# Attention over a graph: the sums of one chunk in five as 16-bit products of a high and a low part

## What was changed

Of each tile's five chunks the third takes another way to its sums. ScalarE, in place of widening its one-hots, writes a 16-bit high part of all 505 weighted values per partition, divided by LO; VectorE writes the 16-bit low part, what the high part times LO leaves, a step later; TensorE multiplies the 16-bit one-hots, kept in a buffer of their own, by both parts at once, 202 columns, in five products that come one step later than the chunk's sums came before. High and low sums lie in two parts of the same PSUM bank. Once a tile, ScalarE copies the high sums too, and GpSimd adds them to the low ones. The scales of values, exponentials and counts are shifted to fit 16 bits. The two parts live in buffers (`aT`) of the stage before, whose rows of ones ScalarE writes again at the end of the attention.

```diff
+SPLIT = (2,)
+    def low_part(X, e):
+        v.wait_ge(k.w_hi.sem, k.w_hi.at(X, nth(e)))
+        v.scalar_tensor_tensor(w_parts[:, :, 0, :], w_parts[:, :, 1, :], -LO, wv[e % 2][:], ALU.mult,
+                               ALU.add).then_inc(k.w_lo.sem, 1)
...
     def vector_step(X, c, first=False, chunks=CP):
+        for x, e in lagged(X, c, 4, first, chunks):
+            if is_split(e):
+                low_part(x, e)
         for x, e in lagged(X, c, 2, first, chunks):
             score(x, e)
...
     def denominate(X, b):
...
+        pool.tensor_tensor(sums[b][:], sums[b][:], high_sums, ALU.add).then_inc(k.w_added.sem, 1)
...
     def total(X, e):
+        if is_split(e):
+            pe.wait_ge(k.w_lo.sem, k.w_lo.at(X, nth(e)))
+            pe.wait_ge(k.hot.sem, k.hot.at(X, e))
+            for g in range(CHUNK):
+                t = pe.matmul(pr[:, 0:2 * P].rearrange("p (w n) -> p w n", w=2)[:, :, 0:AV],
+                              hs_of(e)[:, g].rearrange("p a t -> p (a t)"), w_parts[:, g, :, :],
+                              start=False, stop=True, skip_group_check=True)
+            t.then_inc(k.summed.sem, 1)
+            return
...
     def tensor_step(X, c, first=False, chunks=CP):
...
+        for x, e in lagged(X, c, 4, first, chunks):
+            if is_split(e):
+                total(x, e)
         for x, e in lagged(X, c, 3, first, chunks):
-            total(x, e)
+            if not is_split(e):
+                total(x, e)
...
+    def high_part(X, e):
+        a.wait_ge(k.weighted.sem, k.weighted.at(X, e))
...
+        a.activation(w_parts[:, :, 1, :], wv[e % 2][:], ACT.Copy, scale=1.0 / LO).then_inc(k.w_hi.sem, 1)
...
     def widen(X, e):
+        if is_split(e):
+            a.wait_ge(k.wide.sem, k.wide.at(X, e - 1))
+            a.sem_inc(k.wide.sem, 1)
+            return
...
     def copy_sums(X, e):
...
+        a.activation(high_sums, pr[:, P:P + AV], ACT.Copy, scale=LO)
         a.activation(sums[b][:], pr[:, 0:AV], ACT.Copy).then_inc(k.totalled.sem, 1)
...
         for x, e in lagged(X, c, 2, first, chunks):
             exponent(x, e)
+        for x, e in lagged(X, c, 3, first, chunks):
+            if is_split(e):
+                high_part(x, e)
         for x, e in lagged(X, c, 1, first, chunks):
             evacuate(x, e)
             widen(x, e)
...
     def scalar():
...
+        a.wait_ge(k.degreed.sem, k.degreed.at(PAIRS - 1, last_tiles - 1))
+        for i in range(2):
+            a.activation(k.aT[i][D:D + 1, :].rearrange("o (j p) -> o j p", p=P), under(k.ones[D:D + 1, :], RING), ACT.Copy)
```

More of the change, by code:

```diff
@@ L1 @@
+import math
 from contextlib import ExitStack
@@ L56 @@
 CLIP = 10.0
+SPLIT = (2,)
+BY_W = 2.0 * LO
 FULLEST = 255.5
@@ L94, in at, with __init__ @@
         return X * self.per + (e + 1 + self.base)
+class BeatAgain(Beat):
+    def __init__(self, k, old, n, per):
+        self.sem, self.base, self.per = old.sem, n, per
+        k.sigs.append(self)
 class Kernel:
@@ L607, in units @@
         v.reciprocal(per_unit[:], unit[:]).then_inc(k.q_per.sem, 1)
-        v.tensor_tensor(k.score_unit[:], unit[:, 0:1], unit[:, 1:2], ALU.mult).then_inc(k.q_per.sem, 1)
-        v.tensor_copy(k.v_unit[:], unit[:, 2:3])
+        v.scalar_tensor_tensor(k.score_unit[:], unit[:, 0:1], TOP, unit[:, 1:2], ALU.mult, ALU.mult).then_inc(k.q_per.sem, 1)
+        v.tensor_scalar(k.v_unit[:], unit[:, 2:3], TOP, None, ALU.mult)
         v.wait_ge(k.q_per.sem, k.q_per.at(2))
@@ L1118, in attention_signals @@
     k.added = k.sig("added")
+    k.w_hi, k.w_lo, k.w_added = (BeatAgain(k, old, GROUPS, n) for old, n in (
+        (k.bt, 2 * len(SPLIT)), (k.val, 2 * len(SPLIT)), (k.prod, 2)))
     k.row_out, k.col_out = ([Beat(k, f"at_{x}{b}", n) for b in range(2)] for x, n in (("row_out", 16 * CHUNKS + 16), ("col_out", 16)))
@@ L1139, in attention_and_adjacency @@
     hs = [k.buf(ctx, f"hs{i}", [P, CHUNK, P // 2, 2], BF16) for i in range(2)]
-    hs_wide = [k.buf(ctx, f"hs_wide{i}", [P, CHUNK, P], F32) for i in range(HOMES)]
+    hs_wide = [None if i in SPLIT else k.buf(ctx, f"hs_wide{i}", [P, CHUNK, P], F32) for i in range(HOMES)]
+    hs_kept = {c: k.buf(ctx, f"hs_kept{c}", [P, CHUNK, P // 2, 2], BF16) for c in range(CP) if c % CHUNKS in SPLIT}
+    w_parts = k.aT[0][:, 0:CHUNK * AV].bitcast(F16).rearrange("p (g w n) -> p g w n", g=CHUNK, w=2)
+    high_sums = k.aT[1][:, 0:AV]
+    log_by = k.buf(ctx, "log_by", [P, 1], F32)
     hd = [k.buf(ctx, f"hd{i}", [P, CHUNK, HIGH_D, LOW_D // 2, 2], BF16) for i in range(2)]
@@ L1211, in sync_step, with is_split, nth, hs_of @@
                 store_turned(x, e // CHUNKS)
+    def is_split(e):
+        return e % CHUNKS in SPLIT
+    def nth(e):
+        return (e // CHUNKS) * len(SPLIT) + SPLIT.index(e % CHUNKS)
+    def hs_of(e):
+        return hs_kept[e] if is_split(e) else hs[e % 2]
+    def low_part(X, e):
+        v.wait_ge(k.w_hi.sem, k.w_hi.at(X, nth(e)))
+        v.scalar_tensor_tensor(w_parts[:, :, 0, :], w_parts[:, :, 1, :], -LO, wv[e % 2][:], ALU.mult,
+                               ALU.add).then_inc(k.w_lo.sem, 1)
     def score(X, e):
@@ L1267, in one_hots @@
         v.wait_ge(k.wide.sem, k.wide.at(X, e - 2))
+        if is_split(e):
+            v.wait_ge(k.summed.sem, k.summed.at(X, e - CP))
         row_of = [P, CHUNK, P // 2, 2]
-        v.tensor_tensor(hs[i][:], k.count1[:].rearrange("p (a t) -> p a t", t=2).unsqueeze(1).to_broadcast(row_of),
+        v.tensor_tensor(hs_of(e)[:], k.count1[:].rearrange("p (a t) -> p a t", t=2).unsqueeze(1).to_broadcast(row_of),
                         ss[b][:, 0, g, :].unsqueeze(2).to_broadcast(row_of), ALU.is_equal).then_inc(k.hot.sem, 1)
@@ L1311, in denominate @@
         k.settle(pool)
-        pool.tensor_scalar(rden[b][:], sums[b][:, D:D + HEADS], EPS_ATT, None, ALU.add).then_inc(k.denom.sem, 1)
+        pool.tensor_tensor(sums[b][:], sums[b][:], high_sums, ALU.add).then_inc(k.w_added.sem, 1)
+        pool.wait_ge(k.w_added.sem, k.w_added.at(X, b))
+        k.settle(pool)
+        pool.tensor_scalar(rden[b][:], sums[b][:, D:D + HEADS], BY_W * EPS_ATT, None, ALU.add).then_inc(k.denom.sem, 1)
         k.settle(pool)
@@ L1373, in total @@
             t = pe.matmul(pr[:, 0:AV], hs_wide[e % HOMES][:, g, :], wv[i][:, g, :],
-                          start=g0 + g == 0, stop=g0 + g == GROUPS - 1)
+                          start=g0 + g == 0, stop=True, skip_group_check=True)
         t.then_inc(k.summed.sem, 1)
@@ L1384, in build @@
                 pe.wait_ge(k.out_c.sem, k.out_c.at(X, u - 2))
-            of, to = hs[i][:, g].rearrange("p a t -> p (a t)"), hd[i][:, g].rearrange("p a b t -> p (a b t)")
+            of, to = hs_of(e)[:, g].rearrange("p a t -> p (a t)"), hd[i][:, g].rearrange("p a b t -> p (a b t)")
             pe.matmul(pc[u % 2][:, part * P:(part + 1) * P], of, to, start=True,
@@ L1410, in exponent @@
         a.wait_ge(k.clipped.sem, k.clipped.at(X, e))
-        a.wait_ge(k.summed.sem, k.summed.at(X, e - 2))
+        if (e - 2) % CHUNKS in SPLIT:
+            x, e2 = (X, e - 2) if e >= 2 else (X - 1, e - 2 + CP)
+            a.wait_ge(k.w_lo.sem, k.w_lo.at(x, nth(e2)))
+        else:
+            a.wait_ge(k.summed.sem, k.summed.at(X, e - 2))
         a.activation(wv[i][:, :, D:D + HEADS], sc[i][:].rearrange("p (g h) -> p g h", h=HEADS), ACT.Exp,
-                     scale=k.score_unit[:]).then_inc(k.exped.sem, 1)
+                     bias=log_by[:], scale=k.score_unit[:]).then_inc(k.exped.sem, 1)
     def copy_q(X, b):
@@ L1417, in copy_q @@
         a.activation(flat(q2[b][:]), k.q2[:, 2 * X + b, :], ACT.Copy).then_inc(k.q_in.sem, 1)
+    def high_part(X, e):
+        a.wait_ge(k.weighted.sem, k.weighted.at(X, e))
+        a.wait_ge(k.summed.sem, k.summed.at(X, e - (SPLIT[-1] - SPLIT[0] or CHUNKS)
+                                            if e % CHUNKS == SPLIT[-1] else e - CHUNKS + (SPLIT[-1] - SPLIT[0])))
+        a.activation(w_parts[:, :, 1, :], wv[e % 2][:], ACT.Copy, scale=1.0 / LO).then_inc(k.w_hi.sem, 1)
     def widen(X, e):
+        if is_split(e):
+            a.wait_ge(k.wide.sem, k.wide.at(X, e - 1))
+            a.sem_inc(k.wide.sem, 1)
+            return
         a.wait_ge(k.hot.sem, k.hot.at(X, e))
@@ L1432, in copy_kv @@
             a.activation(flat(kv[i][:, 2 * n:2 * n + count, :]), pk[n][:, 0:count * 2 * D],
-                         ACT.Copy).then_inc(k.kv_out.sem, 1)
+                         ACT.Copy, scale=1.0 / TOP).then_inc(k.kv_out.sem, 1)
     def copy_sums(X, e):
@@ L1438, in copy_sums @@
         a.wait_ge(k.normed.sem, k.normed.at(X, b - 2))
+        a.wait_ge(k.w_added.sem, k.w_added.at(X, b - 1))
+        a.activation(high_sums, pr[:, P:P + AV], ACT.Copy, scale=LO)
         a.activation(sums[b][:], pr[:, 0:AV], ACT.Copy).then_inc(k.totalled.sem, 1)
@@ L1471, in vector @@
         for i in range(2):
-            v.memset(wv[i][:, :, AV - 1:AV], 1.0).then_inc(k.av_set.sem, 1)
+            v.memset(wv[i][:, :, AV - 1:AV], LO).then_inc(k.av_set.sem, 1)
```

(11 more changed lines are left out.)

## What the kernel has to compute

```python
q = (embeds[rows] @ qW).reshape(e, HEADS, dh)
k = (embeds[cols] @ kW).reshape(e, HEADS, dh)
v = (embeds[cols] @ vW).reshape(e, HEADS, dh)
exp_s = jnp.exp(jnp.clip(jnp.einsum('ehd,ehd->eh', q, k), -10.0, 10.0))
norms = jax.ops.segment_sum(exp_s, rows, num_segments=nvar)[rows]
w = exp_s / (norms + 1e-08)
res = jax.ops.segment_sum(w[:, :, None] * v, rows, num_segments=nvar).reshape(nvar, d)
```

## Where the time went without the edit

| | |
|---|---|
| time, median of 3 runs | 3923.09 us (3922.31 to 3923.29) |
| profiled execution: its time, its span | 3923.84 us, 3921.8 us |
| busy over the span | TensorE 98%, VectorE 44%, ScalarE 35%, GpSimd 15% |
| chain that ended last | TensorE 93%, VectorE 5%, of it `take` 10%, `total` 7%, `query` 3%, `build` 2% |
| `total` over the span: matmuls, busy, mean of one record | 2450 records, 322.0 us, 279 ns |
| `widen`: copies, busy, mean | 245, 180.0 us, 735 ns |
| granted TensorE clock | 0.994 of full speed |

### Its profile

One profiled execution on the slowest core, in us unless ns is written; L12 is line 12 of the kernel. 1 busy time (PEld: TensorE's weight loads), 2 busy tenths in 40 slices (PEclk: granted clock), 3 DMA queues, 4 the chain that ended last, 5 costly groups with the idle time before them and its releaser, 6 DMA issues.

```text
span 3921.8 us, 122765 instructions
## 1 busy us (share of the span) xinstructions
PE 3832.9 (98%) x45431; PEld 3646.3 (93%) x45431; DVE 1713.3 (44%) x4298; ACT 1387.4 (35%) x4250; POOL 603.1 (15%) x728
## 2 busy tenths in 40 slices
PE   5899999999999999999999999999999998999999
PEld 4799999999856669999999999999999998999999
DVE  9999999999953324222222222222222222331211
ACT  6878888888731102221222122212221221111110
POOL 1056666666600000000000000000000000000000
PEclk9999999999999999999999999999999999999999
DMA  3089999999943334555555555555555555666675
GB/s 66 21 200 233 233 238 231 234 233 233 244 140 113 111 102 177 201 205 205 201 201 203 205 201 202 204 205 201 202 203 205 201 202 175 204 220 212 208 216 159
DMA packets 440692, 749.99 MB, mean 191 GB/s; under 512 B 200491, under 2 KB 332203, under 8 KB 440536
## 3 DMA queue, kind: packets, MB, share of 16 engines
q1 hardware_dynamic: 437738, 744.57, 61.9%
q0 software_dynamic: 1360, 2.79, 0.4%
q10 hardware_dynamic: 1438, 0.37, 0.0%
HBM read 621.77 MB, written 83.32 MB: 180 GB/s over the span
## 4 chain that ended last, share of the span: by engine, by line
PE 93%; DVE 5%; issue 1%; ACT 1%; DMA 0%; POOL 0%; SPq 0%; DVEq 0%; ACTq 0%; POOLq 0%
PE sum L2015 50%; PE sum L1629 20%; PE pk L1350 10%; PE pr L1373 7%; PE pq L1362 3%; PE pc L1386 2%; DVE onerank L884 1%; PE l L526 1%; DVE prodb L874 1%; DVE bt L857 1%; DVE vals L867 0%; PE l L510 0%; PE sum L1840 0%; DVE far L862 0%; DVE H L220 0%
## 5 line engine op out<-in xcount | busy, mean ns | idle before, releaser
L2015 PE MATMUL sum<-u,ring 128*128 128x192 f16 x12005 | 993.8, 246 | 0.0
L2015 PEld LDWEIGHTS sum<-u,ring 128*128 128x128 fp8e4 x12005 | 992.7, 98 | 0.3
L2015 PE MATMUL sum<-y,ring 128*128 128x192 f16 x11662 | 962.9, 246 | 0.0
L2015 PEld LDWEIGHTS sum<-y,ring 128*128 128x128 fp8e4 x11662 | 962.2, 98 | 0.0
L1629 PE MATMUL sum<-u,ring 128*128 128x385 f16 (+1 forms) x4802 | 606.5, 287 | 7.0 <-issue 4.6
L1629 PEld LDWEIGHTS sum<-u,ring 128*128 128x128 fp8e4 x4802 | 434.8, 98 | 167.9 <-issue 7.1
L2024 DVE TENSOR_TENSOR z<-lo,sum 128x96 f32<-128x96 f32 x441 | 112.2, 254 | 985.5 <-ACT lo L2039 985.2
L1350 PE MATMUL pk<-kv,hT 128*128 128x192 f16 x4900 | 486.4, 247 | 1.8 <-DVE hT L1242 1.8
L1350 PEld LDWEIGHTS pk<-kv,hT 128*128 128x128 f16 x4900 | 410.5, 99 | 2.1 <-DVE hT L1242 1.9
L1432 ACT ACTIVATE kvs<-pk 128x384 f32<-128x384 f32 x735 | 303.4, 437 | 110.8 <-PE pk L1350 95.9
L2039 ACT ACTIVATE lo<-sum 128x96 f32<-128x96 f32 x441 | 110.6, 251 | 651.6 <-PE sum L2015 651.3
(11 more groups left out here) (269 smaller groups left out, 3084.0 us busy)
## 6 DMA issues: line engine op xcount, KB each, us to landing
ring<-adjacency_t SPq DMA_DIRECT2D x490, 800.0 KB, 4.3
ring<-adjacency SPq DMA_DIRECT2D x147, 896.0 KB, 4.9
rows<-slot_rows_d SPq DMA_DIRECT2D x249, 320.0 KB, 4.0
adjacency<-row SPq DMA_DIRECT2D x49, 800.0 KB, 4.6
adjacency_t<-col SPq DMA_DIRECT2D x49, 800.0 KB, 4.6
col<-row SPq DMA_TRANSPOSE x245, 4.2
X<-H POOLq DMA_DIRECT2D x7, 336.0 KB, 5.6
X<-in_x_dram SPq DMA_DIRECT2D x6, 336.0 KB, 5.3
```

The source lines that it names most:

```text
L2015: m = pe.matmul(ps[r][:, 0:2 * D], w[:, t // 2, :, t % 2], n["this"][:, t, 0:2 * D], start=t == 0, stop=t == TILES - 1)
```

## On the chip

The kernel now needs 1.2% more time.

The changed kernel takes 3970.51 us (3970.13 to 3970.91, 4 runs), where the kernel before took 3922.92 us beside it: 1.0119 times as long, 95% interval 1.0107 to 1.0131, or 47.6 us more. The granted clock is the same, 0.994.

What follows compares the result with a forecast made beforehand. VectorE was taken to bound the attention at about 17.3 us a tile, 0.19 less than before: 9 us over 49 tiles. With perhaps 1 us for rewriting the ones, 8 to 9 us remain: 3915 us, range 3902 to 3930.

Steps and rivals of the forecast that it cites:

- What TensorE saves: TensorE, attention: five 16-bit products, about 0.43 us, replace 1.14 us of 32-bit products a chunk, saving 0.71 us a tile.
- ScalarE ... no limit: ScalarE, attention: exchanges a 735 ns copy for some 0.6 us plus a small copy a tile, so doesn't set the time.
- VectorE at 17.3 us: VectorE, attention tile: 16.42 us busy plus 0.68 low part makes 17.10; with 0.2 idle remaining, about 17.3 us.
- follow TensorE and should go: VectorE, attention: its waits for copied keys, 0.87 of 1.07 idle us a tile, vanish once TensorE is faster.
- the plain sum: VectorE, kernel before plus one operation: 16.42 + 0.68 us a tile stays under TensorE's 17.49, so 3921 to 3927 us.
- The way that the forecast saw to a slower kernel: Attention: late high part makes VectorE wait half a microsecond in each of 49 tiles, about 3938 us; chance of slower 0.18.
- The end of the attention: After the attention's last tile: rewriting the ones costs perhaps 1 us.

## Looking back

### Why the prediction was wrong

The forecast was 3915 us, 8 us faster, with the attention's tile going from 17.49 to 17.3 us; the tile took 18.38 us and the kernel 3970.5. The main cause: the change makes two limits of a tile longer than TensorE's old 17.49 us, both at 18.2 to 18.3 us, one through ScalarE (TensorE waits for queries that it copies late) and one through VectorE (its one-hots last until GpSimd's weighing is over). Lightening either alone gave 4 to 7 us. Copying the queries first and halving the weighing gave 56.8 us together (3913.8 us), and copying them first with a low part of 8 of 101 columns 29.6 us (3941.0 us).

- **What TensorE saves: right.** The five new products of a chunk take 0.45 us on the chain of work, where the ten 32-bit records took 1.15; the forecast had 0.43 and 1.14.
- **"ScalarE ... no limit": the first step that failed.** The forecast compared ScalarE's amounts of work (a 735 ns copy saved against some 600 ns for the high part, which took 621) and not its order. The saved copy falls two steps before the high part, so it doesn't help the step that counts. A tile's queries are copied last in ScalarE's step, and before the change they were ready 0.29 us ahead of TensorE. Moving the chunk's sums one step on empties just that step of TensorE's sums, so that it comes about 1.15 us sooner; ScalarE comes later, by the high part and by exponentials of 404 ns where they took 306. TensorE waits 1.37 us a tile: twice the 0.71 us that it saves. In both runs that lightened VectorE alone (low part of 8 columns: 3966.2 us; half of the weighing: 3964.3 us), TensorE's 16.9 us of work and 1.34 us of this wait filled the tile.
- **VectorE at 17.3 us, since its waits for copied keys "follow TensorE and should go": the second step that failed.** The low part was sized well (681 ns, forecast 680), and the waits did go, from 29.1 to 8.1 us in 600. But the time was not free. While VectorE waited, ScalarE took the exponential and GpSimd started weighing, so that the weighing lay beside VectorE's score product (queries times keys) and its sum, which took as long as ever (654 and 653 ns, then 653 and 653). Once VectorE goes straight on, the weighing starts late more often (in 60% of the steps, before in 40%) and later (0.91 us after the score product, before 0.69), and ends on the source one-hots, which last until it is over: 473 to 641 ns, 0.84 us a tile. The kernels with the whole weighing bear this out: where VectorE waited 29 to 33 us in 600 for keys, these one-hots took 473 and 544 ns on average, and where it waited 0 to 8 us, 614 to 641 ns. VectorE's tile is 17.9 us, not 17.1, with the queries copied first 18.0 in a tile of 18.2. With the weighing halved the one-hots fell to 387 ns; and the kernel before with only one operation of the low part's size added (676 ns a tile) showed 614 ns and 3934.4 us, where the plain sum had no change.
- **The way that the forecast saw to a slower kernel: the right direction by another way.** It was a high part that comes late for VectorE, at 3938 us. The kernel is slower for other reasons, and by three times as much. The high part ended at 717.73 us, and the low part started at 718.32, on the heels of VectorE's own last operation: no wait there. It came late for somebody else, TensorE's queries behind it on ScalarE.
- **The end of the attention:** rewriting the ones was forecast at 1 us and took 1.78; with 1.21 us in which ScalarE first waited for GpSimd's copy of the counts, which the forecast did not have, the end grew by 3.1 us (8.2 us to the next layer's first product in place of 5.0).

The Trainium skill, SBUF — State Buffer, section "SBUF: two separate sides", says that VectorE in a two-port mode (or with two operands from SBUF, against a GpSimd operation that reads SBUF) and GpSimd take the port pair that they share as an exclusive lock, for a whole instruction. The trace agrees: the one-hots that start at 714.88 us beside a weighing that ends at 715.69 end at 715.87, and a weighing that starts at 718.48 beside the low part takes 1.38 us and not 1.00. In which mode the one-hots ran no run shows directly.

What stays open: with the queries copied first, VectorE's tile is 18.0 us, and 17.5 in the kernel before with only an operation of the low part's size added. The difference is in its one-hots (source 637 against 614 ns, destination 418 against 379, five and ten a tile: 0.5 us). Whether the longer exponential, GpSimd's added sum of 0.4 us or the sums' new place moves the collisions there was not tried alone.

### What to carry to other kernels

A buffer's producer that stands last in its engine's step has a slack of its own, and it is found on the timeline, not in busy shares: here it was 0.29 us, and a change that let TensorE come 1.15 us sooner and ScalarE end later turned it into a wait of 1.37 us a tile, the only one that TensorE showed from 400 to 1000 us. Idle time of an engine that shares something with a neighbour is not free room to fill: when VectorE's waits went, GpSimd's weighing fell on its one-hots, and a 0.68 us operation made VectorE's tile 1.5 us longer in the change, and 1.1 us longer where it alone was added to the kernel before. And when taking one cost away brings almost nothing, take two away together before calling either harmless: copying the queries first gave 6.6 us and halving the weighing 6.2 us alone, and both 56.8 us together.

### What the runs showed of the hardware

- VectorE's busy time holds waiting: the same one-hots, 128 x 640 elements, took 0.38 us or up to 1.2 us, by what GpSimd did beside them, with no idle time recorded before them. A VectorE at 97% was not doing 97% of work.
- VectorE's score product and its sum, which run beside the weighing, didn't show it: 654 and 653 ns before, 653 and 653 after.
- An exponential of 128 x 20 elements takes 404 ns with a bias read from SBUF and took 306 without. The Trainium skill, ScalarE: Activation LUTs, section "What ACT_TABLE_LOAD costs", gives about 93 ns for each operand of one value a partition; the trace agrees with 98.
